# An eight-core decoder kernel: order of the transposes in the 16-head attentions, a bank for the second batch's outputs, an earlier shared-expert product, and the keys' silu by sigmoid

## What was changed

In the four 16-head attentions PE transposes unit 0 before it makes the scores of unit 3, DVE copies unit 0 before it takes unit 3's maxima, and ACT does copies earlier in its list. The second batch's outputs are transposed into bank 5 rather than bank 7, without the wait for the first batch's normalisation; in L0a the next step's key products move behind the projection. Before L0x nine `keep_clock` products become two, before L3a seven become six. In L2f the product of the shared expert's silu moves ahead of the sums of the gates. In L3a the keys' silu becomes a sigmoid on ACT and a product on DVE, set among the products of the decays, and one table load goes.

```diff
@@ -391,6 +391,7 @@
         silu_ready = sem("silu_ready")
+        k_sigmoid = sem("k_sigmoid")
         square_ready = sem("square_ready")
@@ -596,9 +597,9 @@
                     unused = {"L3a": PS[3], "L3x": PS[6]}.get(p, PS[4])
-                    keep_clock(4, unused)
+                    keep_clock(1 if p == "L0x" else 4, unused)
                     x_free(p)
-                    keep_clock(8 if p in BIT else 5 if p == "L0x" else 3, unused)
+                    keep_clock(8 if p in BIT else 1 if p == "L0x" else 2 if p == "L3a" else 3, unused)
                 for i in range(B):
@@ -740,11 +741,9 @@
             def values_back(p, i):
-                if i:
-                    pe.wait_ge(on_ready.sem, on_ready.at(p, i - 1))
                 pe.wait_ge(ov_ready.sem, ov_ready.at(p, i))
                 for c in range(4):
-                    mm = pe.transpose(PS[7][:, tok(c)], OVS[:, i, tok(c)], ident)
+                    mm = pe.transpose(PS[(7, 5)[i]][:, tok(c)], OVS[:, i, tok(c)], ident)
                 mm.then_inc(ov_psum.sem, 1)
@@ -764,8 +763,8 @@
                 scores(p, 2)
+                transposes(p, 0)
                 scores(p, 3)
-                transposes(p, 0)
                 transposes(p, 1)
@@ -774,9 +773,7 @@
                 values_back(p, 0)
-                following = NORMED[NORMED.index(p) + 1] if p == "L0a" else {"L0x": "L1x", "L1x": "L2x"}.get(p)
-                if p == "L0a":
-                    keys_ahead(following, p)
+                following = {"L0a": "L0x", "L0x": "L1x", "L1x": "L2x"}.get(p)
                 values_back(p, 1)
@@ -785,7 +782,7 @@
                     project(p, PS[3])
-                if p == "L1x":
+                if p in ("L0a", "L1x"):
                     keys_ahead(following, p)
@@ -1247,13 +1244,16 @@
                 from_psum(0)
-                for m in range(1, UNITS):
-                    from_psum(m)
-                    from_sbuf(m).then_inc(exp_ready.sem, 1)
-                    if m == 2:
-                        copies(0)
-                for m in range(1, UNITS):
-                    copies(m)
+                from_psum(1)
+                from_sbuf(1).then_inc(exp_ready.sem, 1)
+                from_psum(2)
+                copies(0)
+                from_sbuf(2).then_inc(exp_ready.sem, 1)
+                copies(1)
+                from_psum(3)
+                from_sbuf(3).then_inc(exp_ready.sem, 1)
+                copies(2)
+                copies(3)
                 act.wait_ge(pv_psum.sem, pv_psum.at(p, UNITS - 1))
@@ -1472,7 +1472,8 @@
                 act.activation(AB[:, n, :], PS[4][:, tok(n, T)], ACT.Sigmoid, bias=col(f"L3a.b{name}")).then_inc(gates_ready, 1)
-            table(ACT.Silu, 10)
+            act.wait_ge(conv_psum, 1)
+            act.activation(CV[:, 1, :], PT_[1], ACT.Sigmoid).then_inc(k_sigmoid, 1)
@@ -1486,7 +1487,6 @@
-            convolved(1, 0)
             squared(1, 0)
@@ -1619,17 +1619,19 @@
                 dve.wait_ge(ov_psum.sem, ov_psum.at(p, i))
-                o = PS[7].rearrange("p (h s) -> p h s", h=H)
+                o = PS[(7, 5)[i]].rearrange("p (h s) -> p h s", h=H)
                 rd = RD[:, H * i:H * i + H]
             def attention(p):
+                for m in range(UNITS - 1):
+                    softmax_inputs(p, m)
+
                 for m in range(UNITS):
-                    softmax_inputs(p, m)
-
-                for m in range(UNITS):
+                    if m == 1:
+                        softmax_inputs(p, UNITS - 1)
                     if m >= 2:
@@ -1907,21 +1909,21 @@
             dve.tensor_scalar(pick, pick, 2.0, None, ALU.is_lt)
-            dve.drain()
-            dve.tensor_reduce(small(0), a, AX_X, ALU.add)
-            dve.drain()
-            dve.tensor_scalar(small(1), small(0), 1e-9, None, ALU.add)
-            dve.tensor_scalar(small(3), small(0), 1e-9, -0.5, ALU.is_gt, ALU.mult)
-            dve.drain()
-            dve.reciprocal(small(1), small(1))
-            dve.scalar_tensor_tensor(b, last(small(3), 8), 0.5, pick, ALU.add, ALU.mult)
-            dve.drain()
-            dve.scalar_tensor_tensor(small(2), small(0), 1e-9, small(1), ALU.is_gt, ALU.mult)
-            dve.drain()
-            dve.tensor_tensor(a, a, last(small(2), 8), ALU.mult)
             dve.wait_ge(act_ready.sem, act_ready.at(p, 1))
             dve.tensor_tensor(HIDT[:, 0:2, :], HIDT[:, 0:2, :], PS[1].rearrange("p (c t) -> p c t", c=2), ALU.mult).then_inc(shared_ready, 1)
+            dve.drain()
+            dve.tensor_reduce(small(0), a, AX_X, ALU.add)
+            dve.drain()
+            dve.tensor_scalar(small(1), small(0), 1e-9, None, ALU.add)
+            dve.tensor_scalar(small(3), small(0), 1e-9, -0.5, ALU.is_gt, ALU.mult)
+            dve.drain()
+            dve.reciprocal(small(1), small(1))
+            dve.scalar_tensor_tensor(b, last(small(3), 8), 0.5, pick, ALU.add, ALU.mult)
+            dve.drain()
+            dve.scalar_tensor_tensor(small(2), small(0), 1e-9, small(1), ALU.is_gt, ALU.mult)
+            dve.drain()
+            dve.tensor_tensor(a, a, last(small(2), 8), ALU.mult)
             dve.drain()
@@ -1951,6 +1953,9 @@
             for d in range(1, CHUNK):
+                if d == 4:
+                    dve.wait_ge(k_sigmoid, 1)
+                    dve.tensor_tensor(CV[:, 1, :], CV[:, 1, :], PT_[1], ALU.mult).then_inc(silu_ready, 1)
                 dve.drain()
```

More of the change, by code:

```diff
@@ L1909, in _ @@
             dve.tensor_scalar(pick, pick, 2.0, None, ALU.is_lt)
+            dve.wait_ge(act_ready.sem, act_ready.at(p, 1))
+            dve.wait_ge(h_psum.sem, h_psum.at(p, 1))
+            dve.tensor_tensor(HIDT[:, 0:2, :], HIDT[:, 0:2, :], PS[1].rearrange("p (c t) -> p c t", c=2), ALU.mult).then_inc(shared_ready, 1)
             dve.drain()
@@ L1921, in _ @@
             dve.tensor_tensor(a, a, last(small(2), 8), ALU.mult)
-            dve.wait_ge(act_ready.sem, act_ready.at(p, 1))
-            dve.wait_ge(h_psum.sem, h_psum.at(p, 1))
-            dve.tensor_tensor(HIDT[:, 0:2, :], HIDT[:, 0:2, :], PS[1].rearrange("p (c t) -> p c t", c=2), ALU.mult).then_inc(shared_ready, 1)
             dve.drain()
```

## The computation

```python
def _L0_xattn_ref(q, k, v, Wq, Wk, Wv):      # L1 and L2: with biases and an output projection, L1 masked
    qp, kp, vp = relu(q @ Wq.T), relu(k @ Wk.T), relu(v @ Wv.T)
...
    E = NORM * jnp.einsum('bqhd,bkhd->bhqk', qh, kh)      # 16 heads of 8
    A = jax.nn.softmax(E, axis=-1)
    out = jnp.einsum('bhqk,bkhd->bqhd', A, vh)
    return out.reshape(B, N, -1)
...
# _L2_ffn_ref: a shared expert, and 2 of 8 routed experts
    shared_out = jax.nn.silu(xf @ sw1) * (xf @ sw3) @ sw2
    s = jax.nn.sigmoid((xf @ router_w.T).astype(jnp.float32))
    _, topk_idx = jax.lax.top_k(s + router_bias, TOP_K)
    s_sel = jnp.take_along_axis(s, topk_idx, axis=1)
    gates = jnp.where(denom > 1e-09, s_sel / (denom + 1e-09), 1.0 / TOP_K)
...
# _L3_attn_ref: gated delta rule
    k = jax.nn.silu(_short_conv_1d(x @ Wk + bk, k_conv)).reshape(B, S, h, d)
    k = k / (jnp.linalg.norm(k, axis=-1, keepdims=True) + 1e-06)
...
# four layers, 12 residual steps; x is (16, 128, 128) float32
    x = x + _L0_attn_ref(_layernorm(x, axis=-1), ...)
    x = x + _L0_xattn_ref(_layernorm(x, axis=-1), ctx_1024, ctx_1024, ...)
    x = x + _L0_ffn_ref(_layernorm(x, axis=-1), ...)
...
```

## Where the time went without the edit

| what | us |
|---|---|
| time, median of 3 runs | 304.95 (304.3 to 308.53) |
| the profiled execution's own time | 304.21 |
| span of its slowest core (5), granted clock 0.858 | 302.4 |
| span of core 7, granted clock 0.966 | 285.7 |
| PE busy on core 5 | 260.1 (86%) |
| DVE busy on core 5 | 178.4 (59%) |
| ACT busy on core 5 | 164.7 (54%) |
| `keep_clock` products on core 5, L593, x394 | 60.6 |

### One profiled run, no edit

How to read it: one execution, slowest core, us unless ns; L and a number is a source line. 1 busy time by engine, 2 the same in 40 slices (tenths; PEclk the granted TensorE clock), 3 DMA queues, 4 the chain that set the end, 5 groups by cost and what they waited for, 6 DMA issues and landing times.

```text
span 302.4 us, 5010 instructions; the slowest of 8 cores (285.0 to 302.4 us)
## 1 busy us (share of the span) xinstructions
PE 260.1 (86%) x1825; PEld 197.8 (65%) x1825; DVE 178.4 (59%) x536; ACT 164.7 (54%) x391; POOL 64.0 (21%) x64
## 2 busy tenths in 40 slices
PE   1889989987999999998969989989999799577692
PEld 1756673666875997464959755558887578376482
DVE  2468447666488525664465464745554798996333
ACT  3777457676568743474586605837257436420450
POOL 2000049400555200000000008000001554990000
PEclk9999999999988888887676888877868889759979
DMA  6999700000000003000000000100000000000000
GB/s 158 324 309 267 257 3 0 2 0 2 0 0 2 2 1 107 0 2 2 0 0 0 1 2 0 55 17 0 2 1 0 1 2 0 1 2 0 1 0 17
DMA packets 3872, 11.67 MB, mean 39 GB/s; under 512 B 772, under 2 KB 1924, under 8 KB 3464
## 3 DMA queue, kind: packets, MB, share of 16 engines
q1 hardware_dynamic: 3560, 11.25, 12.2%
q10 hardware_dynamic: 288, 0.11, 0.1%
HBM read 11.22 MB, written 0.13 MB: 38 GB/s over the span
## 4 chain that ended last, share of the span: by engine, by line
PE 50%; issue 20%; DVE 14%; ACT 7%; POOL 5%; DVEq 2%; DMA 1%; POOLq 0%; ACTq 0%
PE PSA L593 8%; PE PSA L676 7%; PE PSA L873 3%; PE PSA L738 2%; PE PSA L727 2%; ACT L1208 2%; DVE MX L1615 2%; PE PSA L885 2%; PE PSA L1028 1%; PE PSA L984 1%; PE PSA L891 1%; PE PSA L1109 1%; PE PSA L1093 1%; PE PSA L747 1%; PE PSA L604 1%
## 5 line engine op out<-in xcount | busy, mean ns | idle before, releaser
L593 PE MATMUL PSA<-ONES 128*128 128x128 f32 x394 | 60.6, 315 | 0.0
L593 PEld LDWEIGHTS PSA<-ONES 128*128 128x128 f32 x394 | 58.4, 231 | 1.3 <-issue 0.8
L676 PE MATMUL PSA<-KM,QN 128*128 128x512 f32 x64 | 33.6, 655 | 2.1 <-ACT SOME L1289 0.9
L1208 ACT ACT_TABLE_LOAD x26 | 33.4, 1283 | 2.1 <-PEq L2274 1.7
L1235 ACT ACTIVATE PH<-PSA,MX 128x128 f32<-128x128 f32 x64 | 18.3, 369 | 8.0 <-DVE MX L1615 7.6
L676 PEld LDWEIGHTS PSA<-KM,QN 128*128 128x128 f32 x64 | 12.2, 205 | 15.5 <-issue 9.2
L1615 DVE TENSOR_REDUCE MX<-PSA 128x8 f32<-128x1024 f32 x12 | 14.7, 1223 | 8.1 <-PE PSA L676 5.8
L727 PE MATMUL PSA<-K,PH 128*128 128x128 f32 x128 | 17.8, 292 | 0.0
L727 PEld LDWEIGHTS PSA<-K,PH 128*128 128x128 f32 x128 | 15.3, 149 | 3.8 <-issue 2.8
L1213 ACT ACTIVATE VEPS<-MV,EPS 128x2 f32<-128x2 f32 x13 | 3.8, 294 | 25.6 <-DVE MV L1560 25.6
L1638 DVE COPY PT<-PSA 128x512 f32<-128x512 f32 x16 | 10.6, 686 | 5.8 <-PE PSA L727 5.8
(11 more groups left out here) (360 smaller groups left out, 550.1 us busy)
## 6 DMA issues: line engine op xcount, KB each, us to landing
W<-in_w SPq DMA_DIRECT2D x1, 2048.0 KB, 18.4
W<-in_w SPq DMA_DIRECT2D x1, 1412.0 KB, 25.5
ROWS<-in_rows SPq DMA_DIRECT2D x1, 1260.0 KB, 13.9
W<-in_w SPq DMA_DIRECT2D x2, 512.0 KB, 23.9
W<-in_w SPq DMA_DIRECT2D x2, 448.0 KB, 16.2
W<-in_w SPq DMA_DIRECT2D x1, 768.0 KB, 10.1
W<-in_w SPq DMA_DIRECT2D x3, 256.0 KB, 22.7
V<-in_conv SPq DMA_DIRECT2D x1, 768.0 KB
```

Source lines behind the costliest of these rows:

```text
L593: pe.matmul(bank[:, 0:P], ONES[:], ONES[:], start=True, stop=True)
L676: return pe.matmul(banks[n], QN[:, n, tok(i)], KM[:, i, 4 * h:4 * h + 4].rearrange("p r t -> p (r t)"), start=p != "L1x", stop=p != "L0a", ...
L1208: act.activation(TABLES[:, k:k + 1], ONES[:, 0:1], func)
```

## Expected

It took a chain across engines as the bound (PE 50%, issue 20%, DVE 14%, ACT 7%). Terms 4.25 + 0.1 + 1.0 + 0.3 = 5.65 us, counted as 5.1, gave 299.8 us, range 296 to 303.5 us.

## On the chip

New time over old: 0.9748, so faster.

The changed kernel took 296.62 us (median of 4, 295.87 to 297.34), the kernel before 304.62 us in the same comparison: a ratio of 0.9748, interval 0.9731 to 0.9764. That is 8.0 us less, where 5.1 us had been counted on. The ratio and its interval are over fast runs alone, so the ratio is not the quotient of the two medians. On two other chips the kernel before took 290.3 and 290.1 us; on the second of them the changed kernel took 281.08 us, a ratio of 0.9693 (0.9668 to 0.9718).

What follows compares the result with a forecast made beforehand.

Steps and rivals of the forecast that it cites:

- The order: 16-head attentions: first unit's transposes and copy ahead of the fourth scores and maxima save 0.5 us per cross attention, 0.35 in L0a.
- The second bank: 16-head attentions: with its own bank the second values-back loses about 0.6 us of its 0.72 us wait, four times.
- The keep-clock products before L0x: Ahead of L0x: cutting seven products (1.5 us or more) pays for 1.1 us of moved key products, 0.1 us over.
- The shared expert's product: L2f experts: DVE's product can start near 198.35, soon after its silu, so PE's wait shrinks and 1.0 us is saved.
- the new silu: L3a keys: the 1.28 us Silu table load goes, but convolution, sigmoid, product and square leave a gain of 0.1 us.
- one keep-clock product: Before L3a: one keep-clock product fewer gives 0.2 us.
- The slower way: L0x: fewer keep-clock products lower the granted clock, matmuls stretch 8 us, ending near 307 us; slower by over 2%: 0.04.

## Afterwards

### Why the time fell by more than was predicted

**Main cause.** The order of the work and the second bank in the four 16-head attentions. At the full clock putting the old order back alone lengthens these stages by 3.48 us, and one bank alone by 2.35 us; the two do not overlap. On the chip of the first timing (304.6 us before), read from the traces, the order gave 2.7 us (0.67, 1.07, 0.42 and 0.57 in L0a, L0x, L1x and L2x) and the bank 2.5 us (0.59, 0.59, 0.68, 0.68), 5.2 of the 8.0 us. The earlier shared product gave 1.17 us and the keep-clock products before L0x, net of the key products moved there, 0.68 us. These make 7.1 us. The other 0.9 us are not placed: single cores differ by up to 2 us in stages that the change leaves alone (L1f took 15.9 us on one core of before and 17.9 us on another), with the granted clock, and the time is that of the slowest core.

**The order: right mechanism, too small a size.** The forecast gave 0.35 us for L0a and 0.5 us for each cross attention, 1.85 us. It was 2.7 us on the chip of the forecast and 3.5 us at the full clock. One link was mis-sized: the forecast had the fourth scores come 0.7 to 1.0 us later. In L2x at the full clock they came 0.56 us later, since 0.31 of the 0.87 us for which the transposes held PE lay in its wait for the second shift; DVE's first copy came 2.1 us earlier, PE's wait of 0.56 us for it went, and ACT's copy of the second unit was done just as the fourth exponentials became possible, so it did not hold them up. From there to the end of the attention the full 1.02 us was kept. Which other link of the forecast was too dear cannot be said, as it does not give them one by one. In L1x and L2x at a granted clock of 0.81 PE's own passes are longer (a float32 scores pass every 0.53 us in place of 0.43), and the gain is 0.42 and 0.57 us, near the 0.5 us forecast; but the forecast read its durations from a core at the high clock, where 0.74 and 1.02 us came, so the nearness is luck.

**The second bank: right.** 0.6 us were forecast, four times, and 0.58 to 0.59 us were measured at the full clock. With one bank PE waits 0.71 us for the normalised first batch; with two it does not. In L0a the wait had been filled: the key products of L0x stood in it, and PE was not idle there before (0.72 us in the other three). So in L0a the bank's 0.59 us were bought by moving 0.88 us of key products onto the path ahead of L0x. By the traces these two alone would have lost 0.3 us; this pair was not run alone.

**The keep-clock products before L0x: term mis-sized.** The forecast let seven products of 1.5 us pay for 1.1 us of key products and booked 0.1 us, although its own two figures leave 0.4. With the seven products put back alone the kernel is 1.55 us longer in L0x, and the key products hold PE for 0.88 us in their new place, which leaves 0.67 us. It all lies on the path, since PE and not X was last there: the transposes of L0x begin 0.73 us after the normalised X in place of 1.41.

**The shared expert's product: right.** 1.0 us was forecast, 1.17 us came at the low clock, and with the late product alone put back L2f is 1.26 us longer at the full clock and PE waits 1.56 us for it.

**L3a: wrong in the silu.** 0.3 us were forecast, 0.1 for the new silu and 0.2 for one keep-clock product. The keep-clock product gave its 0.2: the transposes begin 0.22 us earlier at the full clock. The new silu cost 0.17 us instead of giving 0.1, as the old silu put back alone shows. From the normalised X to DVE's first product of the scan the stretch went from 22.30 to 22.25 us at the full clock (22.07 with the old silu put back), and from 23.76 to 23.93 on core 4 at the low clock. The load of the table had been behind the convolution, not on the path, and the product moved to DVE pushed a scaling of DVE beside a product of POOL.

**The slower way.** The forecast's rival was a fall of the granted clock in L0x, at a price of 8 us. The clock was 1.00 there before and after, so it did not happen. Where it did fall to 0.81, in L1x and L2x of the changed kernel, an attention took 2.7 and 2.5 us more, so the price was too high for that level. With the seven products put back alone, L1a behind L0x ran at 0.94 to 0.95 on three cores and took 37.6 us in place of 35.4, but so did one core of the kernel with only the old order put back, which has two products. On the first chip all eight cores ran at the low level from L1a on in the changed kernel, and two of eight before; no run shows whether the change had a part in that. On another chip the changed kernel ran at 0.96 to 0.98 and the kernel before at 0.955 to 0.972.

**The range.** The forecast of 299.8 us stood 3.2 us above the median; the time lay inside the range, 0.6 us from its lower end. The forecast gave 0.62 to a change within 2% and 0.34 to more than 2% faster, and the second came. It had cut its sum from 5.65 to 5.1 us, expecting some hand-over to eat a part; outside L3a the parts did not eat each other, and the cut went the wrong way.

### What to carry to other kernels

Where several engines pass tiles along, look for the engine that waits ahead of a long step of the next unit, and put the hand-over of the finished unit there: it costs the next unit only what exceeds the wait. A reused PSUM bank that ties two independent batches together costs one full round between engines (here 0.6 us) each time; if other work fills that wait, ask where this work goes when the wait is gone (here 0.88 us onto the path). Before an operation is moved to another engine to save a table load, see whether the load was on the path at all, and what its new neighbour will then meet.

### What the runs showed of the hardware

The same kernel took 304.6 us on one chip and 290.1 to 290.3 us on two others, with mean granted clocks of 0.86 to 0.97 over the cores on the one and 0.955 to 0.972 on the others. Once it took 305.4 us on one of these too, with the cores of one die at 0.84 to 0.89. Compare stages, and cores at like clocks, before comparing times.

At a granted clock of 1.00 a stage that the edits leave alone mostly agrees to 0.03 us from core to core and chip to chip (L1a 35.36 to 35.39 us), so that parts of 0.2 us can be read from the traces where the time's interval is 0.5%.

At a granted clock of 0.81 a float32 scores pass of L2x came every 0.52 to 0.53 us, evenly, where it was 0.43 us at 1.00.

A scaling of DVE over 128 x 32 values took 0.18 us alone and 0.35 us when POOL's product was under way; on core 4 of the changed kernel it ended at 210.87 and POOL's at 210.84, and all eight cores show the same pair. The Trainium skill, "SBUF — State Buffer", section "SBUF: two separate sides", says that a GpSimd instruction and a DVE instruction in a two-port mode take a shared pair of ports as an exclusive lock: the one that starts first holds it for its whole instruction, and the other is blocked. By that rule the trace agrees, as DVE's instruction ended with POOL's; whether it ran in such a mode the trace does not say.

A table load took 1.28 us on ACT here, and where ACT had nothing else to wait for, its next work began 1.40 us after the load's start (208.91 to 210.31 on core 4 of the changed kernel).
